# A selective scan with routed experts: Gelu events, expert order, state copies and the last stage rearranged

**Profile.** How to read it: one execution, slowest core, us unless ns; L and a number is a source line. 1 busy time by engine, 2 the same in 40 slices (tenths; PEclk the granted TensorE clock), 3 DMA queues, 4 the chain that set the end, 5 groups by cost and what they waited for, 6 DMA issues and landing times.

```text
span 3514.4 us, 54895 instructions
## 1 busy us (share of the span) xinstructions
PE 3018.5 (86%) x18212; PEld 2191.7 (62%) x18212; DVE 3110.4 (89%) x3117; ACT 2722.7 (77%) x4698; POOL 2637.7 (75%) x1380
## 2 busy tenths in 40 slices
PE   6947889898999999898989899989999898989810
PEld 4636666676666666666667666667666666766500
DVE  4767999998989999998999899999999899989635
ACT  4826888888878888888888888888888888888611
POOL 1107888788878888887888787988888788878443
PEclk9968999999999999999999999999999999999965
DMA  5633233433334333433344333433443334433378
GB/s 187 254 138 109 85 102 118 138 126 113 114 123 133 118 110 113 161 115 110 116 138 129 114 109 126 142 115 108 126 144 111 112 117 139 132 114 98 107 275 304
DMA packets 190905, 469.66 MB, mean 134 GB/s; under 512 B 19776, under 2 KB 20288, under 8 KB 186407
## 3 DMA queue, kind: packets, MB, share of 16 engines
q1 hardware_dynamic: 179111, 428.49, 37.3%
q0 software_dynamic: 11520, 37.76, 3.4%
HBM read 385.42 MB, written 80.75 MB: 133 GB/s over the span
## 4 chain that ended last, share of the span: by engine, by line
PE 48%; DVE 26%; issue 14%; ACT 6%; DMA 4%; POOL 1%; DVEq 1%; SPq 0%; POOLq 0%; ACTq 0%
DVE h L1028 19%; PE hT L1235 11%; PE FP L1189 8%; PE hT L1241 6%; PE hT L1257 3%; PE FP L1241 3%; DVE yacc L1038 3%; PE FP L1209 3%; ACT ch L780 2%; PE hT L1114 2%; PE FP L1203 2%; PE FP L1187 2%; PE FP L1216 1%; PE FP L1198 1%; DMA out<-s_sb 1%
## 5 line engine op out<-in xcount | busy, mean ns | idle before, releaser
L594 POOL TENSOR_TENSOR dbx<-spl,bbc 128x1024 f32<-128x1024 f32 x1024 | 2400.6, 2363 | 435.5 <-DVE h L1028 422.8
L1028 DVE TENSOR_TENSOR_SCAN h<-dA,state,dbx 128x512 f32<-128x512 f32 x2048 | 2478.3, 1263 | 121.1 <-ACT dA L774 59.6
L774 ACT ACTIVATE dA<-sp,A 128x512 f32<-128x512 f32 x2048 | 1406.9, 688 | 295.2 <-DVE h L1028 286.0
L780 ACT ACTIVATE ch<-hT,cc 128x512 f32<-128x512 f32 x1536 | 1039.4, 677 | 173.1 <-PE hT L1235 86.7
L1235 PE MATMUL hT<-eye_sb,h 128*128 128x128 f32 x6144 | 953.4, 279 | 94.6 <-ACT ch L780 88.2
L1235 PEld LDWEIGHTS hT<-eye_sb,h 128*128 128x128 f32 x6144 | 729.4, 143 | 316.3 <-ACT ch L780 254.2
L1241 PEld LDWEIGHTS hT<-eye_sb,ch 128*128 128x128 f32 x4096 | 476.3, 143 | 338.4 <-issue 185.7
L1241 PE MATMUL hT<-eye_sb,ch 128*128 128x128 f32 x4096 | 574.2, 278 | 66.3 <-ACT ch L780 64.4
L1038 DVE SCALAR_TENSOR_TENSOR yacc<-hT,cc,yacc 128x512 f32<-128x512 f32 x504 | 370.4, 735 | 52.3 <-PE hT L1235 52.3
L1257 PE MATMUL hT<-eye_sb,h 128*128 128x128 f32 x2048 | 345.7, 280 | 23.4 <-DVE h L1028 19.7
L1189 PE MATMUL FP<-wgu,xgT 128*128 128x512 f32 x640 | 318.4, 600 | 0.0
(11 more groups left out here) (191 smaller groups left out, 2052.7 us busy)
## 6 DMA issues: line engine op xcount, KB each, us to landing
bbc<-bt_scratch SPq DMA_DIRECT2D x512, 256.0 KB, 3.8
wgu<-in_ew SPq DMA_DIRECT2D x160, 512.0 KB, 3.8
wd<-in_ew SPq DMA_DIRECT2D x80, 512.0 KB, 3.9
y_scratch<-yo SPq DMA_DIRECT2D x80, 256.0 KB, 4.6
sw<-in_ew SPq DMA_DIRECT2D x32, 512.0 KB, 3.5
h<-in_x SPq DMA_DIRECT2D x8, 1024.0 KB, 9.6
spl<-u_scratch SPq DMA_DIRECT2D x32, 256.0 KB, 3.8
sp<-d_scratch SPq DMA_DIRECT2D x32, 256.0 KB, 4.0
```

The costliest lines, as they stand in the source:

```text
L594: pool.tensor_tensor(dbx[:, k % 2, at, :], spl[:, at, :], bbc[:, k, :].unsqueeze(1).to_broadcast([P, 2, T]), ALU.mult).then_inc(dbx_done, 1)
L774: act.activation(dA[g % 2][:], sp[:, g, :], ACT.Exp, scale=A[:, g, n % NS:n % NS + 1])\
L780: act.activation(ch[:, s - 1, :], hT[0 if s == 3 else s - 1][:], ACT.Copy, scale=cc[:, c * TS + s, q:q + 1]).then_inc(ch_done, 1)
L1028: dve.tensor_tensor_scan(h[:, n % 2, g, :], dA[g % 2][:], dbx[:, n % 2, g, :], state[:, g, begin:begin + 1], ALU.mult, ALU.add).then_inc(s ...
```

**Starting point.**

| what | before |
|---|---|
| median of 3 runs | 3513.77 us (3510.4 to 3517.83) |
| the profiled execution's own time | 3516.33 us |
| its span in the profile | 3514.4 us |
| PE busy (TensorE) | 3018.5 us, 86% |
| DVE busy (VectorE) | 3110.4 us, 89% |
| ACT busy (ScalarE) | 2722.7 us, 77% |
| POOL busy (GpSimd) | 2637.7 us, 75% |
| chain that ended last | PE 48%, DVE 26%, issue 14%, ACT 6%, DMA 4% |

**Reference program.**

```python
xn = layernorm(x)
# s: the scan
z = layernorm(xn) * norm_w + norm_b
dt = softplus((z @ x_proj_dt.T) @ dt_proj_w.T + dt_proj_b)      # [b, l, 512]
for t in range(2048):
    h = exp(dt[t][..., None] * A) * h + (dt[t] * z[t])[..., None] * B[t]   # [b, 512, 64]
    y[t] = h @ C[t]
s = (y + xn * D) @ out_proj_w.T
# g: the experts; expert(x) = (gelu(x @ G + gb) * (x @ U + b1)) @ W2 + b2
ffn = xn + sum(shared experts) + sum(p_k * routed expert_k for the top 2)
out = x + s * silu(ffn)
```

**Modification.** The table of turns is split in two, one for the first seven chunks (`USUAL`) and one for the last (`FINAL`), both in a new order and with several parts allowed in one slot. A chunk's ten routed blocks get one Gelu event, cut in two where the ring of eleven `gu` rows wraps; the last chunk has a second event. Products and down projections run one chunk behind, and the last chunk does all 20 that are then outstanding, so none is left for the last stage. ScalarE copies the result of `rdown` in place of VectorE, and VectorE copies the scan's last column to `state` in place of ScalarE. The last stage is written out without loops, with three buffers for routed rows and for two of its other inputs; the last chunk's expert sum and `s` stay in SBUF.

```diff
-ORDER = [("y",), ("w",), *routed(0, 0), ("s", 0), *routed(0, 1), ...
+USUAL = [(0, 1, "tok", 0), (0, 1, "rgate", 0), (0, 1, "hid", 0), (1, 1, "rdown", 0), (1, 1, "y"), ...
+FINAL = [(0, 1, "y"), (2, 1, "w"), (0, 1, "hid", 0), (0, 1, "tok", 0), (0, 1, "s", 0), ...
+RING = BPC + 1
+BY_DVE = ("up", "sdown")
-BY_DVE = ("rdown", "up", "sdown")
...
 # ScalarE
+                elif kind == "rdown":
+                    act.wait_ge(yo_out, block_of(turn, c) * 16 + HEAD)
+                    act.activation(yo[:], ffn[:], ACT.Copy).then_inc(bank_freed, 1)
...
-            def gelu(c, h):
-                act.wait_ge(bank_freed, ORD[c, ("rgate", h, NB - 1)] + 1)
-                act.activation(gu[:, :, 0:F], gu[:, :, 0:F], ACT.Gelu).then_inc(gelu_done, 1)
-                if h == 0:
+            def gelu(c, turn):
+                done = [t for t in plans[c].order[:plans[c].order.index(turn)] if t[0] in ("rgate", "gate")][-1]
+                act.wait_ge(bank_freed, ORD[c, done] + 1)
+                for a, b in PIECES[c, turn]:
+                    act.activation(gu[:, a:b, 0:F], gu[:, a:b, 0:F], ACT.Gelu).then_inc(gelu_done, 1)
+                if GELU_OF[c] == turn:
                     act.activation(hid[:].rearrange("p a b c -> p (a b c)"), hid[:].rearrange("p a b c -> p (a b c)"),
                                    ACT.Gelu).then_inc(shared_gelu, 1)
...
                 times_c(3)
-                act.activation(state[:, :, q:q + 1], h[:, (n - 1) % 2, :, T - 1:T], ACT.Copy).then_inc(state_done, 1)
 # VectorE
-                if kind == "rdown":
-                    dve.wait_ge(yo_out, block_of(turn, c) * 16 + HEAD)
-                    dve.tensor_copy(yo[:], ffn[:]).then_inc(bank_freed, 1)
-                elif kind == "up":
+                if kind == "up":
...
                 scan(0)
                 if n:
+                    dve.wait_ge(scan_done, n * G + HEAD)
+                    dve.tensor_copy(state[:, :, q:q + 1], h[:, (n - 1) % 2, :, T - 1:T]).then_inc(state_done, 1)
                     y_add()
...
+            weigh(0)
+            for c in range(LAST):
+                weigh(c + 1)
+                finish(c)
 # GpSimd
-                pool.tensor_copy(idx[:], tok_sb[:, bass.ds(v, 1)]).then_inc(idx_done, 1)
-                wait_alone(pool, idx_done, v + 1)
-                pool.indirect_dma_start(xg[:], None, xn_dram, bass.IndirectOffsetOnAxis(idx[:, 0:1], 0))\
+                pool.indirect_dma_start(xg[:], None, xn_dram, bass.IndirectOffsetOnAxis(tok_sb[:, v:v + 1], 0))\
                     .then_inc(xg_in, 16)
...
 # SyncE, last stage
+            load_x(0)
...
+            load_f(0)
+            load_f(1)
...
+            load_s(0)
+            load_s(1)
...
+            for c in range(LAST):
+                if c:
+                    sp.wait_ge(out_dma[(c - 1) % 2], (c + 1) // 2 * 16)
+                    load_x(c + 1)
+                sp.wait_ge(o4_done, c + 1)
+                sp.dma_start(out_v[c], x4[c % 2]).then_inc(out_dma[c % 2], 16)
+                if c + 3 < LAST:
+                    load_f(c + 3)
+                    load_s(c + 3)
 # TensorE, after the scan
             part(CHUNKS, ("y",), 0)
-            part(CHUNKS, ("hid", 0, 0), 0)
-            for j in range(NB):
-                for k in range(FT):
-                    part(CHUNKS, ("rdown", 0, j), k)
-                if j + 1 < NB:
-                    s_part(j)
-                    part(CHUNKS, ("hid", 0, j + 1), 0)
+            for s in range(TS):
+                s_part(s)
```

More of the change, by code:

```diff
@@ L17 @@
+import itertools
 from contextlib import ExitStack
@@ L64 @@
[L64 to L83, removed]
+LAST = CHUNKS - 1
+RING = BPC + 1
+BY_DVE = ("up", "sdown")
+SIZE = {"y": 1, "w": 1, "hid": 1, "rdown": FT, "tok": 1, "rgate": 1 + G, "s": G, "gate": G, "up": G, "sdown": 1 + SH * FT,
+        "skip": 1, "gelu": 0}
+USUAL = [
+    (0, 1, "tok", 0), (0, 1, "rgate", 0), (0, 1, "hid", 0), (1, 1, "rdown", 0), (1, 1, "y"), (0, 1, "tok", 1),
+    (0, 1, "rgate", 1), (0, 1, "hid", 1), (1, 1, "rdown", 1), (1, 1, "w"), (0, 1, "s", 0), (2, 1, "hid", 2),
+    (0, 1, "rdown", 2), (0, 1, "tok", 2), (2, 1, "s", 1), (1, 1, "s", 2), (0, 1, "s", 3), (1, 1, "rgate", 2),
+    (1, 1, "hid", 3), (0, 1, "tok", 3), (1, 1, "rgate", 3), (1, 1, "gate", 0, 0), (0, 1, "gate", 0, 1),
+    (2, 1, "tok", 4), (1, 2, "rgate", 4), (0, 1, "skip", 1), (0, 1, "gate", 1, 0), (0, 1, "rdown", 3),
+    (0, 1, "hid", 4), (0, 1, "rdown", 4), (0, 1, "gate", 1, 1), (1, 1, "tok", 5), (5, 1, "gelu", 0),
+    (2, 1, "up", 0, 0), (0, 1, "hid", 5), (1, 1, "rgate", 5), (0, 1, "tok", 6), (0, 1, "up", 0, 1),
+    (0, 1, "up", 1, 0), (1, 4, "up", 1, 1), (1, 1, "rdown", 5), (0, 1, "hid", 6), (1, 1, "rdown", 6),
+    (0, 1, "rgate", 6), (0, 1, "sdown", 0), (0, 1, "hid", 7), (3, 1, "tok", 7), (1, 1, "rgate", 7),
+    (0, 1, "sdown", 1), (0, 2, "rdown", 7), (0, 1, "skip", 2), (0, 1, "hid", 8), (0, 1, "tok", 8),
+    (1, 1, "rgate", 8), (0, 1, "rdown", 8), (2, 1, "hid", 9), (0, 1, "tok", 9), (1, 1, "rgate", 9),
+    (1, 1, "rdown", 9), (1, 1, "skip", 3), (1, 1, "sdown", 2), (0, 1, "sdown", 3),
+]
@@ new lines @@
+FINAL = [
+    (0, 1, "y"), (2, 1, "w"), (0, 1, "hid", 0), (0, 1, "tok", 0), (0, 1, "s", 0), (0, 1, "rgate", 0), (0, 1, "s", 1),
+    (0, 1, "rdown", 0), (0, 1, "hid", 1), (0, 2, "rdown", 1), (0, 1, "tok", 1), (0, 1, "gate", 0, 0),
+    (0, 1, "hid", 2), (0, 1, "rdown", 2), (0, 1, "rgate", 1), (0, 1, "tok", 2), (0, 1, "rgate", 2), (0, 1, "hid", 3),
+    (0, 1, "rdown", 3), (0, 1, "gate", 0, 1), (0, 1, "gate", 1, 0), (0, 1, "tok", 3), (0, 1, "gate", 1, 1),
+    (0, 1, "rgate", 3), (0, 1, "tok", 4), (0, 1, "rgate", 4), (0, 1, "hid", 4), (0, 1, "rdown", 4),
+    (1, 1, "gelu", 0), (0, 1, "tok", 5), (0, 3, "s", 2), (0, 1, "hid", 5), (1, 1, "rgate", 5), (0, 1, "rdown", 5),
+    (0, 1, "hid", 6), (0, 1, "rdown", 6), (0, 1, "tok", 6), (0, 1, "rgate", 6), (0, 3, "up", 0, 0), (1, 1, "tok", 7),
+    (0, 1, "rgate", 7), (0, 1, "hid", 7), (0, 1, "rdown", 7), (0, 1, "tok", 8), (0, 2, "s", 3), (0, 1, "hid", 8),
+    (0, 1, "rgate", 8), (0, 1, "tok", 9), (0, 1, "rdown", 8), (0, 1, "up", 0, 1), (0, 1, "rgate", 9),
+    (0, 1, "hid", 9), (0, 1, "rdown", 9), (0, 2, "up", 1, 0), (1, 3, "up", 1, 1), (0, 1, "skip", 1),
+    (4, 1, "gelu", 1), (0, 2, "sdown", 0), (2, 1, "hid", 10), (0, 1, "rdown", 10), (0, 1, "hid", 11),
+    (0, 2, "rdown", 11), (0, 1, "sdown", 1), (0, 1, "hid", 12), (0, 1, "rdown", 12), (1, 1, "hid", 13),
+    (0, 1, "rdown", 13), (0, 1, "hid", 14), (0, 1, "rdown", 14), (0, 1, "sdown", 2), (0, 1, "hid", 15),
+    (0, 1, "rdown", 15), (0, 1, "hid", 16), (0, 1, "sdown", 3), (0, 1, "skip", 2), (0, 1, "rdown", 16),
+    (0, 1, "hid", 17), (1, 2, "rdown", 17), (0, 1, "hid", 18), (1, 2, "rdown", 18), (0, 1, "hid", 19),
+    (0, 1, "skip", 3), (1, 1, "rdown", 19),
+]
@@ new lines, with __init__ @@
+class Plan:
+    def __init__(self, table):
+        self.order, self.end = [], {}
+        self.pe, self.act, self.dve, self.pool, self.sp = {}, {}, {}, {}, {}
+        free, latest, product = 0, (0, 1), (0, 0)
+        for gap, dense, *turn in table:
+            turn = tuple(turn)
+            kind = turn[0]
+            self.order.append(turn)
+            if kind == "gelu":
+                q, place = divmod(latest[0] * 4 + latest[1] - 1 + gap, 4)
+                assert q < NS
+                self.act.setdefault((q, place + 1), []).append(turn)
+                product = max(product, (q + 1, 0))
+                continue
+            at = free + gap
+            for k in range(SIZE[kind]):
+                self.pe.setdefault(at + k // dense, []).append((turn, k))
+            last = self.end[turn] = at + (SIZE[kind] - 1) // dense
+            free = last + 1
+            q, j = divmod(last, 3)
+            place = ((q, 2), (q, 3), (q + 1, 1))[j]
+            if kind in BY_DVE:
+                self.dve.setdefault((q, j + 2), []).append(turn)
+            elif kind != "skip":
+                self.act.setdefault(place, []).append(turn)
+                latest = max(latest, place)
+            if kind == "hid":
+                self.pool.setdefault(max(product, (1, 0)), []).append(turn)
+                product = (q + 1, 0)
+            if kind == "tok":
+                self.pool.setdefault((q + 1, 1), []).append(turn)
+            if kind == "rdown":
+                self.sp.setdefault(q + 1, []).append(("wd", *turn))
+                self.sp.setdefault(q + 2, []).append(("yo", *turn))
+            if kind == "rgate" or kind in ("gate", "up") and turn[2] == FT - 1:
+                self.sp.setdefault(q + 1, []).append(turn)
+        assert free <= NS * 3
+        q = self.end[("y",)] // 3
+        for at, what in ((2, "f"), (q + 1, "xT"), (9, "xn"), (self.end["s", TS - 1] // 3 + 2, "s")):
+            self.sp.setdefault(at, []).append((what,))
@@ L86, in block_of @@
+usual, final = Plan(USUAL), Plan(FINAL)
+plans = [usual] * (CHUNKS - 1) + [final]
 def block_of(turn, c):
-    return batch(turn, c) * NB + turn[2]
```

(226 more changed lines are left out.)

68 lines of the change are left out of this document (29 added, 39 removed).

**Predicted.** The prediction took VectorE to set the scan stage's pace. Its terms, -30 + 27 + 10 - 55, came to about -48 us, plus a little from ScalarE's freer queue: 3460 us, range 3405 to 3505 us.

**After the run.** The kernel now needs 12.8% more time.

The changed kernel takes 3964.63 us (median of four runs, 3961.73 to 3966.42) against 3514.85 us before (median of four): 1.128 times as long, with a 95% interval of 1.1261 to 1.13. The profiled execution has a span of 3959.9 us.

What follows compares the result with a forecast made beforehand.

Steps and rivals of the forecast that it cites:

- 512 tiny state copies: Scan stage, engine swap: copies VectorE gains, estimated at 80 us from a 157 ns operation; net of routed copies, 27 us worse.
- routed copies: Scan stage, engine swap: VectorE loses 80 copies of 667 ns, 53 us.
- VectorE sets the pace of the scan: Scan stage: work added to VectorE counts almost in full; work off ScalarE counts only where VectorE waits for it.
- The last stage: After the scan: 35 us off the flush of five blocks, about 20 us from fewer transfers; 55 us gained.
- The Gelu events: Scan stage: 16 events become nine, 4 to 5 us back for each that goes, some 30 us gained.
- The final chunk: Last chunk of the scan: all 20 remaining expert blocks run there, TensorE has little room; 10 us more.
- The strongest way to the other side: Throughout the scan: TensorE and VectorE wait on each other, 0.2 us in 512 steps, 100 us, near 3560 us; slower overall 0.08.

**Why the prediction was wrong.**

**What decided the outcome.** The change moved a four-element copy from ScalarE to VectorE, 512 times, and on VectorE each took 1406 ns on average, 720 us in all, because it was held until a product of GpSimd had ended: 510 of the 512 copies end 24 to 38 ns after the end of a product, and the two that came after the last product took 139 and 171 ns. With that copy alone back on ScalarE, and everything else as changed, the kernel took 3417.54 us in place of 3964.63 us: the copy's place cost 547 us. With that copy alone moved in the old kernel, it took 4061.29 us in place of 3515.02 us: 546 us again. With the copy left on VectorE but written as a reduction over one element, it took 135 ns and the kernel 3425.76 us. With GpSimd's products cut in two and nothing on VectorE touched, the copies fell to 745 ns on average and the kernel to 3655.86 us.

**The step that failed.** The prediction said that VectorE "gains 512 tiny state copies", priced each by the nearest small operation, 157 ns, and came to 80 us. For the same copy written as a reduction that price would have been close (135 ns); for the copy itself it was short by a factor of nine (1406 ns). The 157 ns belonged to a statistics instruction in the first stage (20 to 165 us of the span), before GpSimd's first product, at 281 us; the price of a copy beside GpSimd's products was in no row of the kernel before. There, GpSimd's products alone took 2400.6 us of a span of 3514.4 us, and the only copies that VectorE made in the scan stage read PSUM (667 ns for 512 elements). The prediction priced an instruction by its size and did not ask what another engine was doing meanwhile.

The Trainium skill has the rule, in "SBUF — State Buffer", section "Who interferes with whom": a VectorE instruction in a 2-port mode, which a copy within SBUF can enter, and a GpSimd instruction block each other for whole instructions, whoever comes second waiting, and a reduction on trn2 never enters such a mode. The trace agrees for the copy (139 ns after the last product, 1402 ns at the median) and for the reduction (126 to 161 ns beside products). That a product is held by a copy, no row here shows: the 1024 products took 2331 to 2390 ns. What exactly is held, the runs here cannot show.

**How 720 us of copies became 450 us of time.** VectorE also lost 53 us of routed copies, and its idle time before scans and y additions fell from 121.1 + 52.3 = 173.4 us to 74.1 us, about 99 us: the copies partly stood where VectorE had waited for ScalarE or TensorE. Some 47 us are only how the rows count, since a copy's row overlaps its neighbours' by about 0.09 us. That leaves the 520.6 us by which the scan stage grew. The last stage gave 73.4 us back.

**What held, and what did not.**
- That VectorE sets the pace of the scan, so that work added there counts almost in full: in the main right for a load of this size, since 547 of the copies' 720 us came through, and it made the mis-sized term as dear as it was. For a small load it is not shown. With the state copy as a reduction on VectorE (512 of 135 ns, 69 us) the kernel took only 8 us more than with the copy on ScalarE, 3425.76 against 3417.54 us, hardly more than the runs scatter. And in the kernel before, the chain that ended last ran through TensorE for 48% of the span and through VectorE for 26%; VectorE led it, with 54%, only in the changed kernel.
- The last stage, forecast to gain 55 us: from the last scan's start to the end it gained 73.4 us in the changed kernel and, with the copy on ScalarE, 70.4 us (206.0 to 135.6). The way was right; the term was some 15 to 18 us too small. Most of that lies in the stretch up to the first combination, where five expert blocks no longer have to be finished: the prediction took 53 us for it, from a window that began at 3323 us, and expected 35 us back. The last scan began at 3308.4 us, and the stretch went from 68.6 to 18.5 us. These are VectorE's first combinations, before and in the changed kernel:

```profile
3376.97 2.74 DVE L1070 SCALAR_TENSOR_TENSOR dbx<-sp,top,dbx 128x512 f32<-128x512 f32 x4 [17.37 <-DMA spl<-y_scratch,idx]
...
3845.87 2.74 DVE L1112 SCALAR_TENSOR_TENSOR spl<-sp,top,spl 128x512 f32<-128x512 f32 x4 [15.28 <-DMA gu<-y_scratch,slot_u]
```

- The Gelu events, forecast to give back 30 us: about right in sum. From the table load to 1 us after the load back, VectorE stood idle some 75 us in the 16 events before and some 49 us in the nine events of the kernel with the copy on ScalarE, so 26 us came back. The price per event was read from the dear kind: the eight events with the shared Gelu cost 6.50 us each, the eight without it about 2.9 us each. Here is one of the cheap ones, from the kernel before, and one of the seven-row events that remain, from the kernel with the copy on ScalarE:

```profile
1785.16 1.28 ACT L749 ACT_TABLE_LOAD   x1
...
1789.76 1.28 DVE L1028 TENSOR_TENSOR_SCAN h<-dA,state,dbx 128x512 f32<-128x512 f32 x1 [2.72 <-ACT dA L774]
```

```profile
1211.01 1.28 ACT L797 ACT_TABLE_LOAD   x1
1212.30 2.43 ACT L797 ACTIVATE gu<-gu 128x1792 f32<-128x1792 f32 x2
...
1219.14 1.28 DVE L1068 TENSOR_TENSOR_SCAN h<-dA,state,dbx 128x512 f32<-128x512 f32 x1 [5.98 <-ACT dA L822]
```

- The final chunk, forecast to lose 10 us because all 20 remaining expert blocks run in it: it lost 35 us. With the copy on ScalarE the scan stage as a whole went from 3025.3 to 3004.2 us, a gain of 21 us where the Gelu events, the final chunk and the routed copies (-30, +10 and -53) come to 73. The first seven chunks together gained 56 us (from 2647.9 to 2591.8), and the final chunk gave 35 us back. Here is the final chunk before, then with the copy on ScalarE (stretch, length, then busy time of PE, PEld, DVE, ACT and POOL, clock, DMA):

```profile
2931.00:3308.40 377.40, 349.17 (x2166) 256.21 (x2166) 356.52 (x337) 318.81 (x560) 310.24 (x154) 0.98 0.36 111
...
2873.90:3286.30 412.40, 376.15 (x2234) 270.91 (x2232) 353.83 (x329) 331.13 (x592) 315.60 (x155) 0.97 0.38 124
```

In that chunk VectorE's waits for TensorE's transposes ahead of the y additions grew from 5.7 to 38.8 us, as its groups show, before and with the copy on ScalarE:

```profile
L1038 DVE SCALAR_TENSOR_TENSOR yacc<-hT,cc,yacc 128x512 f32<-128x512 f32 x63 | 46.3, 735 | 5.7 <-PE hT L1235 5.7
...
L1078 DVE SCALAR_TENSOR_TENSOR yacc<-hT,cc,yacc 128x512 f32<-128x512 f32 x63 | 46.7, 741 | 38.8 <-PE hT L1293 38.4
```

Whether the number of blocks or their order makes TensorE late there was not tried apart.
- The strongest way to the other side, as the prediction named it, was that the new order makes TensorE and VectorE wait on each other throughout the scan, for 100 us. That did not decide the outcome: without the copy the kernel is 97 us faster than before, and the waits for transposes grew by 33 us in the final chunk and by 8 us in all the others.
- Without the copies' cost the kernel lands near the 3460 us that were forecast (3417.54 or 3425.76 us, both inside the stated range). That is partly luck: the last stage gave more than its term and the final chunk took more.

**What to carry to other kernels.**

Before an instruction moves to another engine, ask what that engine shares with its neighbours during that stage, and price the instruction by a row of the same form in the same stage, beside the same neighbours; a row of equal size from another stage is no price. If a tiny instruction shows a duration far above its shortest one, set its end against the ends of instructions on other engines: here all but the last two copies ended with a GpSimd product, which no semaphore and no wait in the table of waits shows. The repair can be as small as another form of the same copy: 1406 ns became 135 ns.

**What the runs showed of the hardware that was not expected.**

A wait for another engine can be counted as busy time: the copies have 0.0 us of idle time ahead of them and 719.7 us of work, and nearly all of that work is waiting.

Not every VectorE instruction was held beside GpSimd's products. The scans read `dbx` from SBUF and `dA` from PSUM, and ran at an even length beside them. In the kernel after, two scans run back to back inside a pair of products, as its timeline shows:

```profile
1705.07 4.68 POOL L638 TENSOR_TENSOR dbx<-spl,bbc 128x1024 f32<-128x1024 f32 x2 [2.02 <-DVE h L1067]
1706.03 2.43 DVE L1067 TENSOR_TENSOR_SCAN h<-dA,state,dbx 128x512 f32<-128x512 f32 x2
```

All 2048 took between 1246 and 1286 ns, and the products beside them 2331 to 2390 ns.

A held copy does not always get in when a product ends: with products of 1.24 us back to back, 56 of 508 held copies let at least one end pass and completed with a later one; with the longer products of the changed kernel one of 510 did. What decides this is not shown.
